# The order of the front: last weight product ahead of the bias products, gate transpose and second batch's transposes behind the first scores

**Trace summary.** The page is one execution under the profiler, slowest core; times in us unless marked ns, Lnnn a source line. Parts: engine busy times, 40 slices in busy tenths (PEclk is TensorE's granted clock), DMA queues, the critical chain, the costliest instruction groups (busy, mean ns, idle before and its releaser), DMA issues.

```text
span 418.6 us, 7296 instructions
## 1 busy us (share of the span) xinstructions
PE 335.2 (80%) x2057; PEld 269.9 (64%) x2057; DVE 213.9 (51%) x1012; ACT 177.4 (42%) x403; POOL 145.3 (35%) x174
## 2 busy tenths in 40 slices
PE   4759999899898969999419999999989989993000
PEld 4345666466654547666319989999989989993000
DVE  3767660867156854865381861111111145772793
ACT  3554365246532651735506364343434333432440
POOL 3000000000000000377732267777777777553021
PEclk9968999999789986999858999999999999998555
DMA  5999301010101001013236466766966699655411
GB/s 145 276 186 191 79 1 52 2 48 2 50 0 50 2 0 50 15 59 137 66 59 146 145 213 201 241 213 227 208 227 224 214 277 320 204 175 176 137 50 50
DMA packets 66517, 53.54 MB, mean 128 GB/s; under 512 B 16328, under 2 KB 53200, under 8 KB 66480
## 3 DMA queue, kind: packets, MB, share of 16 engines
q1 hardware_dynamic: 61936, 43.70, 38.3%
q0 software_dynamic: 4544, 9.38, 6.8%
HBM read 15.95 MB, written 16.66 MB: 78 GB/s over the span
## 4 chain that ended last, share of the span: by engine, by line
PE 52%; DVE 18%; POOL 7%; ACT 7%; issue 6%; DMA 5%; SPq 2%; DVEq 0%; POOLq 0%
PE psS L773 15%; PE psO L782 14%; POOL sorted_x L495 7%; PE psO L757 6%; DMA xin<-sorted_x 3%; DVE QK L949 3%; PE psW L720 2%; PE psS L764 2%; PE psW L700 2%; ACT QK L577 2%; DVE V L951 2%; PE psS L661 2%; PE psS L659 2%; PE psS L660 2%; PE psW L694 2%
## 5 line engine op out<-in xcount | busy, mean ns | idle before, releaser
L495 POOL DMA_INDIRECT sorted_x<-rec,slots x64 | 61.7, 964 | 190.2 <-DVEq L1038 171.3
L502 POOL DMA_INDIRECT results<-yo,rows x78 | 76.1, 975 | 49.2 <-DVE yo L1068 22.9
L594 ACT ACTIVATE probs<-psS 128x512 f32<-128x512 f32 x78 | 46.6, 597 | 90.9 <-PE psS L773 89.7
L782 PE MATMUL psO<-wdn,probs 128*128 x624 | 83.4, 277 | 1.9 <-ACT probs L594 0.8
L773 PE MATMUL psS<-xe,w_tile 128*128 128x128 f32 x624 | 84.3, 279 | 0.2 <-ACT xe L597 0.2
L782 PEld LDWEIGHTS psO<-wdn,probs 128*128 128x128 f32 x624 | 76.1, 192 | 3.3 <-issue 3.1
L773 PEld LDWEIGHTS psS<-xe,w_tile 128*128 128x128 f32 x624 | 77.6, 196 | 0.4 <-issue 0.4
L1068 DVE COPY yo<-psO 128x128 f32<-128x128 f32 x78 | 22.7, 292 | 91.3 <-PE psO L782 83.2
L630 ACT ACTIVATE probs<-psS,neg_log_s,r_k 128x1024 f32<-128x1024 f32 x32 | 38.5, 1202 | 62.1 <-PE psS L661 62.1
L757 PE MATMUL psO<-probs,V 128*128 128x512 f32 x128 | 62.1, 610 | 0.0
L659 PE MATMUL psS<-qT_hi,kT_hi 128*128 128x512 f32 x64 | 37.9, 592 | 0.0
(11 more groups left out here) (192 smaller groups left out, 411.8 us busy)
## 6 DMA issues: line engine op xcount, KB each, us to landing
w_tile<-wup SPq DMA_DIRECT2D x78, 256.0 KB
sorted_x<-no_token SPq DMA_DIRECT2D x2, 2535.0 KB, 26.6
xin<-sorted_x SPq DMA_DIRECT2D x78, 64.0 KB
X<-in_L_attn_x_dram SPq DMA_DIRECT2D x4, 512.0 KB, 5.5
stage_up<-in_L_ffn_w_up_dram SPq DMA_DIRECT2D x8, 256.0 KB, 3.0
stage_dn<-in_L_ffn_w_down_dram SPq DMA_DIRECT2D x8, 256.0 KB, 3.2
QK<-results SPq DMA_DIRECT2D x4, 512.0 KB, 4.6
V<-results SPq DMA_DIRECT2D x4, 512.0 KB, 6.1
```

What stands on the lines that cost most here:

```text
L495: pool.indirect_dma_start(xs[h][:, :], bass.IndirectOffsetOnAxis(ap=slots[:, h, c, t:t + 1], axis=0), rec[:, h * HT + t, :], None).then_in ...
L502: pool.indirect_dma_start(zs_dram[h][:, :], bass.IndirectOffsetOnAxis(ap=rows[:, h, i:i + 1], axis=0), yo[:, t % OUTS, :], None).then_inc( ...
L594: act.activation(hT[:, t % 2, :], psU[:, t % 2, :], ACT.Gelu).then_inc(hT_ready, 1)
L782: ins = pe.matmul(psY[:, t % 2, :], hT[:, t % 2, c * P:(c + 1) * P], w, start=(c == 0), stop=(c == IC - 1))
```

**Timings so far.**

- median of 3 runs: 417.13 us (416.09 to 419.82)
- profiled execution, own time: 420.31 us
- its span: 418.6 us
- mean granted TensorE clock: 0.905
- PE busy: 335.2 us (80%)
- DVE busy: 213.9 us (51%)
- ACT busy: 177.4 us (42%)
- POOL busy: 145.3 us (35%)
- chain that ended last: PE 52%, DVE 18%, POOL 7%, ACT 7%, issue 6%, DMA 5%

**Task.**

```python
x = x + _layernorm(_L0_attn_ref(_layernorm(x, axis=-1), ...), axis=-1)
# _L0_attn_ref:
q = jnp.einsum('bsd,ed->bse', x, Wq) + bq
k = jnp.einsum('bsd,ed->bse', x, Wk) + bk
v = jnp.einsum('bsd,ed->bse', x, Wv) + bv
qn = _layer_norm(q)
kn = _layer_norm(k)
scores = jnp.einsum('bse,bte->bst', qn, kn) / jnp.sqrt(jnp.float32(D))
attn = jax.nn.sigmoid(scores - jnp.log(jnp.float32(S)))
out = jnp.einsum('bst,bte->bse', attn, v)
proj = jnp.einsum('bsd,ed->bse', out, Wo) + bo
return proj * layerscale
# then, with the new x:
x = x + _layernorm(_L0_ffn_ref(_layernorm(x, axis=-1), ...), axis=-1)
```

**Patch.** In the list of the order, wc changes places with wb. The transpose of the gate's weights (gt), the two groups of transposes of the second batch (xT 1) and VectorE's statistics of that batch move from ahead of the first score tile to right behind it. The steps keep their numbers but for wb and wc, which exchange theirs; no instruction is added or taken away.

```diff
--- before.py
+++ after.py
@@ -274,15 +274,16 @@
         CHOOSE = ("choose_first", "choose_second", "choose_both")
         SLOTS = ("expert_bases", "tokens_places", "token_slots", "tile_experts", "pack_experts", "gates")
         plan = [("setup", -1, s) for s in (("wa", 0, 0), ("wv", 0, 0))] + [("own", ("stats_x", 0), None)]
-        plan += [("setup", -1, s) for s in (("xT", 0, 0), ("xT", 0, 1), ("wb", 0, 0), ("wc", 0, 0))]
+        plan += [("setup", -1, s) for s in (("xT", 0, 0), ("xT", 0, 1), ("wc", 0, 0), ("wb", 0, 0))]
         plan += [("step", -1, ("qkv", 0, t)) for t in range(BT)]
         plan += [("own", ("std_qkp", 0), None)] + [("step", -1, s) for s in (("kT", 0, 0), ("kT", 0, 1))]
-        plan += [("own", ("scale_q", 0), None)] + [("step", -1, s) for s in (("qT", 0, 0), ("qT", 0, 1), ("gt", 0, 0), ("xT", 1, 0), ("xT", 1, 1))]
-        plan += [("own", ("stats_x", 1), None)]
+        plan += [("own", ("scale_q", 0), None)] + [("step", -1, s) for s in (("qT", 0, 0), ("qT", 0, 1))]
         NJ = B * BT
         for J in range(NJ):
             b, j = divmod(J, BT)
             plan.append(("scores", J, None))
+            if J == 0:
+                plan += [("step", J, s) for s in (("gt", 0, 0), ("xT", 1, 0), ("xT", 1, 1))] + [("own", ("stats_x", 1), None)]
             if b > 0 and not (b == B - 1 and j == BT - 1):
                 plan += [("step", J, st) for st in back(b - 1).get(j, [])]
             if b + 1 < B:
```

**Outcome.** Change in run time: +0.86%.

| | before | changed |
|---|---|---|
| median of 6 runs each | 417.94 us (416.09 to 420.03) | 422.65 us (418.56 to 423.99) |
| ratio | | 1.0086, 95% interval 1.0045 to 1.0127 |
| profiled execution, own time | 420.31 us | 421.56 us |
| its span | 418.6 us | 419.8 us |
| mean granted TensorE clock | 0.905 | 0.904 |

The changed kernel is slower by about 3.6 us (0.0086 x 417.94). Ratios, and counts of executions by their clock, go by the fast runs alone, and a ratio isn't the quotient of the medians, which lie 4.7 us apart here. So their spans can't be subtracted; they are read by stages.

The account below looks back on a forecast made before the run. The prediction took the kernel to be bound by a serial start, first batch's products and norms and then the handover to the second batch. It summed 417.1 - 0.65 + 1.55 = 418.0 us, range 415.5 to 420.3.

Parts of the forecast that it names:

- the path: At the start: first batch's products and norms, then the handover to the second batch, whose first eviction comes about 0.9 us later.
- a loss at the start carries to the end one for one: From the start to the kernel's end: what the start gains or loses should reach the end in full.
- slower rival: Near 36 us TensorE idles waiting for VectorE, the clock falls, ten more us at half clock: about 422 us; over 1% slower: 0.08.
- second move: Gate transpose, second batch's transposes and statistics behind the first scores: that batch's evictions later, priced at +1.55 us.
- first move: wc ahead of wb: the w_qkv copy runs beside the bias products, VectorE's first eviction starts about 0.65 us earlier, -0.65.

**Why the prediction failed: the path was read rightly, the cost of TensorE's idle time was left out.**

The main cause of the outcome: the statistics of the second batch (`stats_x`) stand on VectorE behind a gate copy that now has to wait for the first scores. With both moves made and only these statistics put back ahead of the scores, the ratio was 1.0015 (0.9987 to 1.0043), against 1.0080 (1.0048 to 1.0111) for the changed kernel beside it: 2.7 of 3.4 us. A delay of VectorE by 1.9 us at the same place, with nothing moved, cost 5.3 us. So most of the loss comes from VectorE's late evictions and from TensorE's idle time behind them. What remains with TensorE's new order but early statistics is 0.6 us, with an interval of -0.5 to 1.8.

**The path was read rightly.** The prediction said that ScalarE's first sigmoid isn't on the chain, that the copy of gate_T and 5.0 us of statistics would stand between the scores and the first eviction of the second batch, and that this eviction would come 0.9 us later overall. In the traces, first weight product to that eviction took 31.17 us before and 31.99, 32.19 and 31.76 after: 0.6 to 1.0 us more. The statistics took 5.05 us from the gate copy.

**That a loss at the start carries to the end one for one was right for the lag, but the lag isn't all.** In the first traces the lag, taken from the first weight product, was 0.8 us at the third score tile and 0.8 at the thirteenth. But with VectorE's evictions delayed by 1.9 us and nothing moved, the kernel lost 5.3 us.

**The step that failed: the sum left out the clock.** The prediction named it as a slower rival (TensorE idle near 36 us, the clock falls again, about 422 us), put 8% on slower by over 1%, and left it out of the 418.0. In one of three traces of the changed kernel it happened: after 2.01 us of waiting for VectorE the granted clock fell to 0.50 (1.2 GHz), the products of the second score tile came every 0.43 us instead of 0.23, and the stage lost 1.4 us more; that execution took 424.05 us. With waits of 1.44 and 1.45 us the clock stayed at 1.00, and those took 421.56 and 418.92. The wait was the longer one because the clock had come back to full at 31.8 us, not at 35.9 or 34.1, so that TensorE finished sooner and VectorE didn't. In the kernel before, TensorE has no wait there to speak of. The 422 us of the rival are near the measured 422.65, but not for its reason alone: it took ten more microseconds at half clock, and the one trace with the fall has it from 38.6 to 42.0 us. That the idle time itself costs was shown on the delay put into the kernel before: 5.3 us, and 2.1 us once 18 transposes that compute nothing filled TensorE's wait (ratios 1.0127 and 1.0051, intervals apart, on different chips). In the changed kernel, filling the wait brought the ratio from 1.0080 to 1.0041, which points the same way, with intervals that meet.

The Trainium skill, "TensorE: Matmul & The Clock Gate", in its section "Why this matters for your kernels", warns that idle gaps between bursts of matmuls bring the clock back to half. The gaps that it warns of are longer than those found here: in the traces the clock stood at 0.50 behind waits of 2.01 and 2.27 us, and the measurement decides. The same page says in Part 1 that the number of slow matmuls at the start varies from run to run of one kernel, as it does here (below).

**Two terms were off and cancelled.** The second move was priced at 1.55 us and measured 1.9 (second qT_lo to eviction 6.46 before, 8.30 to 8.34 after): the gate copy came 3.29 us behind the second qT_lo instead of the 2.95 of the forecast, as the first score product took 0.77 us and not 0.43. ScalarE's two copies of xT, which the prediction doesn't mention, now follow its sigmoid and end 3.3 us later, but in the changed kernel they held up nothing, since VectorE was later still. With the statistics back ahead of the scores the eviction still came 1.0 us later than before: there TensorE waited 1.12 us for the gate copy, which stood behind the statistics, and 0.34 us for xT. ScalarE's table load took 1.28 us; it ran beside the first scores and held up nothing. The Trainium skill, "ScalarE: Activation LUTs", measures about 1283 ns for it under "What ACT_TABLE_LOAD costs", and the trace agrees.

The first move was priced at 0.65 us. From the first weight product to the first eviction the four traces without it took 9.03 to 9.68 us, and the six with it 7.60 to 8.92. Alone it made 0.9990 (0.9963 to 1.0018). Single traces mislead here, since the first products run at half their later pace until the clock's first row in the trace, which begins between 10.2 and 13.3 us. Traces with that row at like times differ by 0.7 to 1.0 us: 8.06 and 9.03 us (row at 11.3 and 11.4), 8.56 and 9.40 (12.1 and 12.3), 8.92 and 9.62 (13.0 and 13.3). So 0.65 was slightly low; that the move hides the copy of w_qkv behind the bias products is as forecast.

**The base was low.** 417.13 us was the median of three runs. Six runs gave 417.94 and, later, 35 runs gave 419.11, with a spread from 415.3 to 421.9. A forecast of a 0.9 us change around 417.13 had a range that ended at 420.3, and single runs of the kernel before alone went past it. That doesn't explain the miss: beside the kernel before, the changed one was slower by 3.1 to 3.6 us and not by 0.9.

**What stays open.** Taken from the first weight product, the traces of the changed kernel lag by 0.6 and 0.8 us without the second fall and by 2.5 with it; the ratios give 3.1 to 3.6 us, with intervals down to 1.4. The delay alone lost 5.3 us, of which 1.9 of delay and 1.3 of slower products are seen in its trace. With the wait filled, times and traces agree (2.1 and 1.9 us). So the missing 1 to 2 us belong to the idle time too, or to falls that the few traces don't show. The mean clocks point to the falls: it was 0.903 or less in 17 of 30 executions of the changed kernel and 5 of 72 of the kernel before, and where it was 0.909 or more (6 and 28 executions), the medians differ by 1.1 us only. But with the second move alone only 2 of 12 executions were at 0.903 or less, and 2.7 us were lost. Where the rest goes was not found.

**What to carry to other kernels.**

When work is moved behind something, ask for each engine's list what stands behind the moved entry in it: here an 8-column gate copy, waiting for the scores, dragged 5 us of statistics along that needed none of it. A delay of another engine that turns into idle time of TensorE should be priced twice, once as the delay and once as slow products after it: here 1.9 us of delay cost 5.3. And a change below half a per cent needs more than three runs of the base before its range is set.

**What the runs showed of the hardware that was not expected.**

The first products of the kernel take twice their time, and the windows show 1.00 there: the eight bias products took 1.91 us in the kernel before and 0.89 in the changed one, where they come later. The trace has no row of the clock that early. Its first row, of full clock, begins at 11.43 us before and at 11.95, 11.27 and 10.20 in the traces of the changed kernel, and the windows show 1.00 ahead of it too. Between these executions of the changed kernel wc took 1.39, 1.48 and 1.16 us. That is why the first move seemed to gain more in some traces than the copy it hides.

The length of a wait doesn't tell alone whether the clock falls behind it. At 345.10 us of the changed kernel's first trace TensorE had waited 1.86 us, and the clock fell at 346.5; with the statistics back ahead of the scores it had waited 1.87 us at 306.75, and the clock stayed at 1.00.

Whether the clock falls at the start of a heavy stretch or behind it makes 1.6 us of difference at one place (the sixteen products of the first batch's logits took 3.36 us in one trace and 1.92 in another), with nothing changed in the code there. One such place is more than the whole effect forecast here (0.9 us).
